# Four score banks, three for the turns, and small transposes in the outputs' PSUM bank

### Which function is being tuned?

```python
def _attn(x, ctx, wq, wk, wv, wo, bo, heads):
    q, k, v = ...                       # 20 heads of 16 features
    sim = einsum('bhid,bhjd->bhij', q, k) * dh ** -0.5
    a = softmax(sim, axis=-1)
    return einsum('bhij,bhjd->bhid', a, v) ... @ wo + bo

h1 = ln(x);  x = attn(h1, h1, q1, k1, v1, o1_w, o1_b) + x
h2 = ln(x);  x = attn(h2, context, q2, k2, v2, o2_w, o2_b) + x
h3 = ln(x);  a, g = split(h3 @ ff_w1 + ff_b1)
return (a * gelu(g, approximate=False)) @ ff_w2 + ff_b2 + x
```

### What does the change do?

The score ring has four banks (0, 1, 2, 7) instead of three, the ring of the turns three (3, 4, 5) instead of four. Most `maxima`, turn 4 and "by feature 2" leave the ring of the turns and write bank 6, the outputs' bank, in the order of a new list, `ob_users`. The copy of such maxima on ScalarE stands one pair later in its program. The output blocks of groups 0 to 2 of a phase come two or three pairs later, so the rings of exponentials have 7 and 9 places instead of 6 and 8. Some steps between halves are moved by a pair or two.

```diff
@@ -42,13 +42,14 @@
 AHEAD = 7
 NEW_QUERIES = (2 * H, 3 * H)
 LATE = 3
-RINGS = (GH + 2, GH + 4)
+RINGS = (GH + 3, GH + 5)
 TERMS = 4
 STACK = TERMS * DH - 1
 ROWS = STACK + 1
 ST, SM, OB, DB = 0, 3, 6, 7
-RING = 3
-TURN_BANKS = (SM, SM + 1, SM + 2, DB)
+SCORE_BANKS = (ST, ST + 1, ST + 2, DB)
+RING = len(SCORE_BANKS)
+TURN_BANKS = (SM, SM + 1, SM + 2)
 ACC = (ST, OB)
 FB, FRING = 2, 4
 STORED = 2
@@ -68,25 +69,37 @@
 FF_FIRST_AT = ((SLOTS - 3, 1), (SLOTS - 2, 1), (SLOTS - 1, 1))
 
 PE_AT = {"turn 2": -5, "turn 3": -1, "by feature 1": 5, "turn 4": 5, "by feature 2": 7, "project 0": 13,
-         "project 1": 13, "features 01": 19, "features 2": 20, "tile A": 21, "tile B": 21, "tile C": 21}
+         "project 1": 13, "features 01": 19, "features 2": 20, "tile A": 21, "tile B": 21, "tile C": 22}
 ACT_AT = {"round 0": 3, "round 1": 5, "round 2": 6, "features 0": 19, "features 1": 19, "features 2": 19,
-          "tile A": 21, "tile B": 21, "tile C": 21}
-DVE_AT = {"inverse": -10, "scale 2": -5, "scale 3": -1, "scale 4": 5, "split 1": 5, "split 2": 8, "residual 0": 13,
+          "tile A": 21, "tile B": 21, "tile C": 22}
+DVE_AT = {"inverse": -8, "scale 2": -5, "scale 3": -1, "scale 4": 5, "split 1": 5, "split 2": 8, "residual 0": 13,
           "stats 0": 13, "residual 1": 13, "stats 1": 14, "normalize": 17, "hi 0": 20, "hi 1": 20, "hi 2": 20,
-          "lo 2": 21, "tile A": 21, "tile B": 21, "tile C": 21}
-SP_AT = {"stack A": 11, "gather": 13, "spread": 19}
+          "lo 2": 21, "tile A": 21, "tile B": 21, "tile C": 22}
+SP_AT = {"stack A": 11, "gather": 14, "spread": 19}
 
 FF_AT = {"turn": 0, "scale": 0, "by feature 1": 1, "round 1": 1, "split 1": 1, "round 0": 1, "by feature 2": 2,
          "split 2": 2, "round 2": 3, "norm": 3, "wb hi 0": 4, "project": 4, "residual": 4, "wb hi 1": 6,
          "wb lo 0": 6, "wb lo 1": 7, "features": 13}
 
-PV_AT = {0: (10, 10, 14, 14), 1: (10, 10, 14, 14), 2: (10, 10, 14, 14), 3: (10, 10, 13, 13), 4: (9, 9, 11, 11)}
+PV_AT = {0: (13, 13, 17, 17), 1: (13, 13, 17, 17), 2: (12, 12, 16, 16), 3: (10, 10, 13, 13), 4: (9, 9, 11, 11)}
 MAXIMA_AT = 0
+ROWS_BEHIND = 1
+BACK_IN_OB = 2
 
 
 def pv_at(g):
 
     return PV_AT[g]
+
+
+def maxima_in_ob(G):
+
+    return G % NG > 1 or (G % NG == 1 and G < NG) or (G % NG == 0 and GH * G in NEW_QUERIES)
+
+
+def turn_in_ob(g):
+
+    return g == LAST
 
 
 def smax_heads(i):
@@ -375,7 +388,7 @@
 
 
 
-    turns = []
+    turns, ob_users = [], []
     for h in range(AHEAD):
         turns += [("smax", h, qt) for qt in range(HT)]
         if h == FIRST_MAXIMA_AT:
@@ -383,25 +396,34 @@
     for i in range(SLOTS):
         for pair in range(2):
             turns += smax_at(i, pair)
+            ob_users += [("outputs", G) for G in range(max(0, i // GH - 2), i // GH)
+                         if GH * 2 * G + pv_at(G % NG)[0] == 2 * i + pair]
             if pair == MAXIMA_AT and maxima_group(i):
-                turns.append(("maxima", maxima_group(i)))
+                (ob_users if maxima_in_ob(maxima_group(i)) else turns).append(("maxima", maxima_group(i)))
             for q, at in ways(i, pair):
-                turns += [("turn", NG * q + g) for g in range(STORED, NG) if at == PE_AT[f"turn {g}"] and q < 3]
-                turns += [("by feature", q, c) for c in (1, 2) if at == PE_AT[f"by feature {c}"] and q < 3]
+                for g in range(STORED, NG):
+                    if at == PE_AT[f"turn {g}"] and q < 3:
+                        (ob_users if turn_in_ob(g) else turns).append(("turn", NG * q + g))
+                for c in (1, 2):
+                    if at == PE_AT[f"by feature {c}"] and q < 3:
+                        (ob_users if c == BACK_IN_OB else turns).append(("by feature", q, c))
                 turns += [("project", q, t) for t in range(HT) if at == PE_AT[f"project {t}"] and q < 3]
                 turns += [("features 01", 1 + q)] * (at == PE_AT["features 01"] and q < 3)
                 turns += [("features 2", 1 + q)] * (at == PE_AT["features 2"] and q < 3)
                 turns += [("tile", f"q{q}{w}") for w in "ABC" if at == PE_AT["tile " + w] and q < 2]
+    ob_users.append(("outputs", GROUPS - 1))
     turn_of = {t: n for n, t in enumerate(turns)}
+    ob_of = {t: n for n, t in enumerate(ob_users)}
 
     def turn_bank(*turn):
-        return TURN_BANKS[turn_of[turn] % len(TURN_BANKS)]
-
-    def turn_done(n):
-
-        kind, k, *rest = turns[n]
+        return OB if turn in ob_of else TURN_BANKS[turn_of[turn] % len(TURN_BANKS)]
+
+    def use_done(kind, k, *rest):
+
         if kind == "smax":
             return smax_used, 2 * k + rest[0] + 1
+        if kind == "outputs":
+            return o_evac, k + 1
         if kind == "maxima":
             return mt_evac, k + 1
         if kind == "turn":
@@ -418,17 +440,13 @@
 
     def turn_wait(*turn):
 
+        if turn in ob_of:
+            return use_done(*ob_users[ob_of[turn] - 1]) if ob_of[turn] else None
         n = turn_of[turn] - len(TURN_BANKS)
-        if n >= 0:
-            return turn_done(n)
-        return (v_evac, 1) if turn_bank(*turn) == DB else None
-
-    def last_turn_in_db():
-
-        return turn_done(max(n for n in range(len(turns)) if TURN_BANKS[n % len(TURN_BANKS)] == DB))
+        return use_done(*turns[n]) if n >= 0 else None
 
     def scores_bank(i, pair):
-        return ST + (2 * i + pair) % RING
+        return SCORE_BANKS[(2 * i + pair) % RING]
 
     def db_half(k):
 
@@ -590,8 +608,9 @@
                 if g == 0 and p % 2 == 0:
                     pe.wait_ge(v_evac, NT * (p // 2) + NT)
                 pe.wait_ge(consts_made, 2)
-                if G:
-                    pe.wait_ge(o_evac, G)
+                free = turn_wait("outputs", G)
+                if free:
+                    pe.wait_ge(*free)
             pe.wait_ge(exp_done, 2 * (GH * G + GH - 1) + kt // 2 + 1)
             for j in range(GH):
                 i = GH * G + j
@@ -605,7 +624,9 @@
 
         def maxima(G):
 
-            pe.wait_ge(*turn_wait("maxima", G))
+            free = turn_wait("maxima", G)
+            if free:
+                pe.wait_ge(*free)
             pe.wait_ge(smax_used, 2 * GH * (G + 1))
             for qt in range(HT):
                 ins = nc.tensor.transpose(ps[0:GH, turn_bank("maxima", G), qt * P:qt * P + P], nm[:, G % 2, qt, :], ident[:, :])
@@ -724,7 +745,7 @@
                 for _, h, qt in smax_at(i, pair):
                     smax(h, qt)
                 scores(i, pair)
-                for G in range(max(0, i // GH - 1), i // GH):
+                for G in range(max(0, i // GH - 2), i // GH):
                     for kt in range(NT):
                         if 2 * GH * G + pv_at(G % NG)[kt] == 2 * i + pair:
                             outputs(G, kt)
@@ -755,7 +776,7 @@
                 if f == MC - 1:
                     ins.then_inc(acc_ready, 1)
 
-        free = last_turn_in_db()
+        free = (exp_done, 2 * SLOTS)
         for n in range(2 * MC):
             if n < MC:
                 pair_of(0, n, {0: (), 1: (0,)}.get(n, (1, 0)))
@@ -906,11 +927,12 @@
             p, l = i // H, i % H
             for pair in range(2):
                 probabilities(i, pair)
-                for G in range(max(0, i // GH - 1), i // GH):
+                for G in range(max(0, i // GH - 2), i // GH):
                     if 2 * GH * G + pv_at(G % NG)[NT - 1] == 2 * i + pair:
                         outputs(G)
-                if pair == MAXIMA_AT and maxima_group(i):
-                    maxima(maxima_group(i))
+                G = maxima_group(i)
+                if G and pair == (MAXIMA_AT + ROWS_BEHIND if maxima_in_ob(G) else MAXIMA_AT):
+                    maxima(G)
                 for q, at in ways(i, pair):
                     next_half(q, at)
             if i in WEIGHTS_AT:
```

### What does the profiler show before the change?

One profiled execution on the slowest core, in us unless ns is written; L12 is line 12 of the kernel. 1 busy time (PEld: TensorE's weight loads), 2 busy tenths in 40 slices (PEclk: granted clock), 3 DMA queues, 4 the chain that ended last, 5 costly groups with the idle time before them and its releaser, 6 DMA issues.

```text
span 271.8 us, 6571 instructions; the slowest of 8 cores (266.5 to 271.8 us)
## 1 busy us (share of the span) xinstructions
PE 237.4 (87%) x1895; PEld 172.8 (64%) x1895; DVE 173.7 (64%) x329; ACT 161.5 (59%) x310; POOL 88.7 (33%) x103
## 2 busy tenths in 40 slices
PE   0097998899999988989989899997899799999995
PEld 0085775555556574545655554654566799999994
DVE  6775377887889964798895396899700457432212
ACT  8375314888887568657786746779835355403321
POOL 7555700113040227011046902028010329533222
PEclk9999999999999999999999998999659799999999
DMA  6998924000110305300004108234140000010001
GB/s 153 266 347 278 368 101 106 11 23 25 22 48 3 118 5 165 119 20 3 2 23 155 34 2 266 79 111 145 30 132 2 0 2 0 2 48 2 2 1 48
DMA packets 12697, 22.21 MB, mean 82 GB/s; under 512 B 3656, under 2 KB 7192, under 8 KB 12664
## 3 DMA queue, kind: packets, MB, share of 16 engines
q1 hardware_dynamic: 11848, 19.57, 23.6%
q0 software_dynamic: 816, 2.23, 2.5%
HBM read 12.08 MB, written 1.74 MB: 51 GB/s over the span
## 4 chain that ended last, share of the span: by engine, by line
PE 72%; ACT 8%; issue 8%; DVE 5%; DMA 5%; ACTq 0%; SPq 0%; POOL 0%; DVEq 0%; POOLq 0%
PE ps L322 25%; PE ps L598 13%; PE ps L566 11%; PE ps L579 8%; PE ps L753 6%; ACT pr L829 4%; DMA wk2r<-wk 3%; DVE nm L1010 3%; PE ps L611 2%; PE ps L522 1%; PE ps L515 1%; DMA qs<-rows 1%; ACT onraw L847 1%; ACT rows L836 1%; PE ps L627 1%
## 5 line engine op out<-in xcount | busy, mean ns | idle before, releaser
L1010 DVE TENSOR_REDUCE nm<-ps 128x1 f32<-128x512 f32 x160 | 101.3, 682 | 25.9 <-PE ps L566 25.2
L829 ACT ACTIVATE pr<-ps 128x512 f32<-128x512 f32 x160 | 86.3, 601 | 24.3 <-PE ps L579 22.5
L579 PE MATMUL ps<-qs,ks 64*128 64x256 f32 x320 | 64.7, 317 | 6.7 <-ACT pr L829 5.5
L566 PE MATMUL ps<-ks,qs 63*128 63x512 f32 x160 | 61.3, 450 | 0.3
L579 PEld LDWEIGHTS ps<-qs,ks 64*128 64x128 f32 x320 | 44.7, 192 | 17.0 <-issue 16.2
L598 PE MATMUL ps<-pr,v 128*17 128x256 f32 x640 | 44.8, 401 | 0.0
L566 PEld LDWEIGHTS ps<-ks,qs 63*128 63x128 f32 x160 | 27.1, 185 | 21.0 <-issue 20.1
L322 PE MATMUL ps<-h,wah 128*128 128x256 f32 x200 | 39.1, 291 | 0.0
L322 PEld LDWEIGHTS ps<-h,wah 128*128 128x128 f32 x200 | 32.0, 198 | 0.8 <-issue 0.7
L927 ACT ACTIVATE gate<-ps,small_sb 128x256 f32<-128x256 f32 x20 | 9.4, 474 | 30.0 <-PE ps L322 30.0
L322 PE MATMUL ps<-h,wal 128*128 128x256 f32 x120 | 26.1, 286 | 0.0
(11 more groups left out here) (126 smaller groups left out, 347.6 us busy)
## 6 DMA issues: line engine op xcount, KB each, us to landing
war<-wa SPq DMA_DIRECT2D x6, 640.0 KB, 5.1
wbr<-wb SPq DMA_DIRECT2D x2, 800.0 KB, 6.6
outs<-onraw SPq DMA_DIRECT2D x8, 128.0 KB, 2.1
qs<-sq POOLq DMA_DIRECT2D x8, 128.0 KB, 2.3
wqk1r<-wqk SPq DMA_DIRECT2D x3, 320.0 KB, 10.1
qs<-sq SPq DMA_DIRECT2D x7, 128.0 KB, 2.4
ks<-sq_v SPq DMA_DIRECT2D x3, 256.0 KB, 5.0
ks<-sq_pr SPq DMA_DIRECT2D x3, 256.0 KB, 3.2
```

The lines of the kernel that those rows point to most:

```text
L566: nc.tensor.matmul(ps[:, turn_bank("smax", i, qt), :], qs[rows_of(h, STACK), h // 2, toks], keys_of(p)[0][rows_of(h, STACK), h // 2, :], s ...
L579: ins = nc.tensor.matmul(ps[:, scores_bank(i, pair), (kt % 2) * HALF:(kt % 2) * HALF + HALF], keys_of(p)[0][rows_of(h, ROWS), h // 2, kt * ...
L829: nc.scalar.activation(pr_pairs[pair][:, i % ring, :, :].rearrange("p k n -> p (k n)"), ps[:, scores_bank(i, pair), :], ACT.Exp, scale=SCA ...
L1010: nc.vector.tensor_reduce(nm[:, G % 2, qt, row:row + 1], ps[:, turn_bank("smax", i, qt), :], AX_X, ALU.max, negate=True).then_inc(smax_use ...
```

### How fast was the old version?

| | before |
|---|---|
| median of 3 runs | 285.59 us (274.5 to 292.13) |
| profiled execution, its own time | 273.49 us |
| its span on the slowest core | 271.8 us |
| spans of the 8 cores | 266.5 to 271.8 us |
| mean granted TensorE clock | 0.962 to 0.987 |
| busy in the span: PE, PEld, DVE, ACT, POOL | 87%, 64%, 64%, 59%, 33% |

### What was predicted before the run?

VectorE and ScalarE were taken to bound attention, with only slack to change: 5.5 us off, 2, 1.2 and about 0.8 back, 1.5 net off 273.5, giving 272.0 us. Range 267 to 286 us.

### What happened to the run time?

The kernel now needs 10.1% more time.

The changed kernel takes 303.62 us (median of 4, 302.7 to 329.05) where the kernel before, run beside it, took 281.0 us (274.5 to 292.13). The ratio is 1.1011, with a 95% interval of 1.0885 to 1.1138: 10% slower. (In some executions of either kernel one die shows a lower clock and the time is longer; the ratio leaves these out.) The prediction was 272.0 us, between 267 and 286.

The account below looks back on a forecast made before the run.

Parts of the forecast that it names:

- What bounds the stage: Attention, about 150 us: VectorE and ScalarE carry the load, so banks can change only the slack between engines.
- The gain: TensorE's waits for exponentials before writing scores: a fourth score bank removes nearly all, 5.5 us off.
- The shorter ring: Ring of the turns, four banks to three: depth falls from about 3.0 to 2.5 pairs, about 0.8 us added.
- VectorE's 20.1 us of waits for TensorE: VectorE's waiting for score maxima in attention: some of it goes with the removed waits; no separate size given.
- The chain in the outputs' bank: Maxima one pair after outputs: TensorE waits for ScalarE's block copy in some ten places, 0.2 us each, 2 us added.
- The new query halves: At two new query halves the maxima's copy falls behind one more exponential before scores: 0.6 us each, 1.2 us added.
- The rival: Attention: outputs' bank and three turn banks tie TensorE, stops starve VectorE, 7 us more, about 279 us; slower outcomes 0.15.

Follow-up runs that it names:

- the later order alone: Changed kernel with banks and their users as before, keeping later outputs, larger rings of exponentials and shifted steps; 282.76 us, ratio 1.0225 to the kernel before.

### Why was the prediction wrong?

The measured 303.62 us (10.1% above before, 1.0885 to 1.1138) lies outside 267 to 286 us, and on the side that was not forecast.

**The main cause** is that the change leaves TensorE less room to run ahead of the engines it feeds, in two ways, each of which by itself costs most of the loss. Changing the split of the banks alone, four for scores and three for the turns, on the old kernel costs 8.2% (ratio 1.0823, 1.064 to 1.1006). Putting the split back and keeping the outputs' bank shared, with its copies of the maxima one pair late, leaves 8.8%, against 2.3% for the later order alone. Taken together they cost 10.1% and not the 17 that 8.2 for the split, 6.6 for the sharing with its late copies and 2.3 for the order add up to. Why they do not add up was not isolated. Part of it can be that sharing also takes 21 users off the short ring: with the split in place, taking the sharing out gave 299.5 us, and leaving it in but making the copies one pair earlier gave 294.4.

**What bounds the stage.** I said that VectorE and ScalarE carry the load and that only slack can change. That held: both have nearly the same busy time after (175.2 and 161.0 us, 173.7 and 161.5 before). But I priced the slack at a few us, and VectorE, 96% busy in one window of 10 us (180 to 190 us, before), has little reserve there with which to make up a starved moment. VectorE's and ScalarE's waits for TensorE grew to 30.4 and 59.2 us.

**The gain: 5.5 us of waits for exponentials before scores.** Right, and as large as said: the wait is gone in the changed kernel, and 0.9 us with the split alone. I took its 5.5 us off the time one for one; what it was worth could not be seen, as with the split alone TensorE then waited 6.1 us for maxima, where it had no such wait before, and the kernel got slower.

**The shorter ring, put at 0.8 us. This is the step that failed.** I took the mean depth, 3.0 pairs down to 2.5, as if the loss went with it. With the split alone the kernel takes 8.2% more, over 20 us; there the depth is 2.25 by the same count (213 users in three banks). Nearest to 2.5 is the changed kernel with its copies one pair earlier: 294.4 us against 282.8 for the later order alone, some 12 us, in which the rest of the sharing is contained. A mean depth hides that TensorE works in program order, with output blocks of 1.06 us between the products. Over one such block VectorE had four maxima in a row before, and with three banks two, after which it waited 0.56 us; that group of four heads went from 6.3 to 7.2 us on all eight cores at full clock. What stops TensorE before an `smax` product also delays the scores and the output block behind it, and with the split alone ScalarE's waits for scores grew from 22.5 to 36.5 us. The row that warned of it was VectorE's 20.1 us of waits for TensorE, which I read only as something that might shrink.

**The chain in the outputs' bank, put at 2 us: mis-sized too.** TensorE's wait at the transposes of the maxima for the copied output block is 2.5 us in total, near what I said. I missed the other end: the next output block waits for the copy of the maxima, 7.7 us in 9 places. Moving that copy one pair earlier cut this wait to 1.0 us and the kernel from 303.6 to 294.4 us (288.4 to 296.8), about 9 us.

**The new query halves, put at 1.2 us more.** There the copy of the maxima falls behind one more exponential, just before the scores that need its rows. The wait for the rows went from 1.0 to 2.6 us, near what I said. But one of the two waits, of 1.4 us, stands where the clock falls to 1.2 GHz, so the wait is not all that it costs.

**The clock, which had no term.** The granted clock of the slowest core fell from 0.967 to 0.909. In attention that is 48 us at 1.2 GHz instead of 3.4 (each group's time by twice its missing clock). One such fall, from 1.00 to 0.50, lies in a window of 2 us in which TensorE was busy 0.57 us. One program passed the same group in 9.4 us at full clock and in about 11.7 us at 0.72, on two cores of one run, and over all such passages a microsecond at 1.2 GHz cost 0.33 us. By that the clock took some 15 of the 34 us that attention lost (148.7 to 183.0 us; 45 x 0.33), and the stalls themselves the other 19. This is an estimate from one profile each; no run held the clock up with the stalls in place. The 11 of 19 groups that some core passes at full clock in both kernels are 12.5 us longer together, which goes with it. The Trainium skill, in "TensorE: Matmul & The Clock Gate", section "A second HAM failure mode: psum-queue depth-cycling", tells of this kind of case, for bf16 products: cycling through PSUM banks leaves short idle times between groups of products, and the clock swings between its two levels. The traces agree: with the split of the banks alone the slowest core's mean clock is 0.913, where it was 0.967 before. The same page of the Trainium skill, section "Terms", reckons the penalty as half of the time spent at 1.2 GHz. Here it is 0.33, and the measurement decides; why it is less was not shown (TensorE's time without a product hardly shrank at the low clock, 1.30 us against 1.35).

**The rival.** It said that the outputs' bank ties TensorE to ScalarE, that three banks tie it to VectorE, and that each stop starves VectorE; it gave 279 us, and I gave all slower outcomes together a chance of 0.15. The mechanism was right. Its size, 7 us above my 272, was about a quarter of what was missing (31.6 us), as it counted one maximum for each stop and had neither the late copy nor the clock.

### What carries over to other kernels?

Where one engine in program order feeds two nearly full engines through rings, judge a bank not by the longest wait that it removes but also by how long the consumer of the ring that gives it up can go on through the longest block in the feeder's program (here 1.06 us against 0.68 us for each maximum: four in a row before, two with a bank less). Before a bank is shared, write down who waits for whom around it in both directions: the wait of the old user for the new one was the larger here (7.7 us against 2.5). And look where the copy that frees the bank stands in the other engine's program: one pair cost about 9 us. When TensorE gets new stalls, put a term for its clock in the sum, from rows of the same kernel at both levels.

### What was not expected of the hardware?

Two cores of one execution of one program differ by 10 us in span (283.1 and 293.2 us, split of the banks alone), at mean granted clocks of 0.951 and 0.913, while a group passed at full clock takes the same time on all eight cores to 0.1 us. An output block of 16 products takes 1.06 us at full clock and 1.91 us at 1.2 GHz, both in the changed kernel:

```profile
123.43 1.06 PE L617 MATMUL ps<-pr,v 128*17 128x256 f32 x16 [0.33 <-ACT onraw L868]
...
128.08 1.91 PE L617 MATMUL ps<-pr,v 128*17 128x256 f32 x16
```
